# A gated convolution and a quantised feed-forward layer on eight cores: earlier rows, an earlier LayerNorm, a second q buffer and a ring of seven slots

**Profile.** One profiled execution on the slowest core, in us unless ns is written; L12 is line 12 of the kernel. 1 busy time (PEld: TensorE's weight loads), 2 busy tenths in 40 slices (PEclk: granted clock), 3 DMA queues, 4 the chain that ended last, 5 costly groups with the idle time before them and its releaser, 6 DMA issues.

```text
span 3410.8 us, 42015 instructions; the slowest of 8 cores (3367.2 to 3410.8 us)
## 1 busy us (share of the span) xinstructions
PE 3313.3 (97%) x15178; PEld 1504.6 (44%) x15362; DVE 1673.2 (49%) x2860; ACT 739.5 (22%) x860; POOL 166.7 (5%) x294
## 2 busy tenths in 40 slices
PE   4998999999999999999999999999999989999999
PEld 2443444444444444444444444444444434444444
DVE  4772762753653854845845615443434333433343
ACT  1230320321321221212311102212122212121222
POOL 0000000000000000000000000000000000000000
PEclk9998999999999999999999999999999989999999
DMA  7578674685786885895863522736362946363624
GB/s 228 198 237 217 228 240 152 237 203 181 243 190 188 267 232 178 266 209 199 265 167 131 153 99 106 181 120 151 109 155 105 131 116 140 132 142 118 154 99 99
DMA packets 330350, 594.21 MB, mean 174 GB/s; under 512 B 247200, under 2 KB 247200, under 8 KB 277920
## 3 DMA queue, kind: packets, MB, share of 16 engines
q0 software_dynamic: 41472, 302.01, 26.6%
q1 hardware_dynamic: 271392, 163.66, 22.7%
q10 hardware_dynamic: 17280, 125.84, 11.6%
HBM read 453.03 MB, written 79.69 MB: 156 GB/s over the span
## 4 chain that ended last, share of the span: by engine, by line
PE 91%; DMA 3%; SPq 2%; DVE 2%; issue 1%; ACT 0%; DVEq 0%; ACTq 0%; POOLq 0%
PE pb L388 17%; PE pb L405 13%; PE pb L407 13%; PE pb L372 12%; PE pb L374 12%; PE pb L373 12%; PE pb L420 11%; SPq L895 1%; DMA wm<-R 1%; DMA X<-H 1%; DMA X<-q 1%; SPq L886 1%; DMA P<-H 1%; SPq L915 0%; DMA W<-x 0%
## 5 line engine op out<-in xcount | busy, mean ns | idle before, releaser
L372 PE MATMUL pb<-X,R 128*128 128x512 bf16 x2008 | 762.9, 380 | 66.6 <-DMA X<-H 62.8
L405 PE MATMUL pb<-R,X 128*128 128x512 fp8e4 x2048 | 777.7, 380 | 17.7 <-DMA X<-q 17.7
L407 PE MATMUL pb<-R,X 128*128 128x512 fp8e4 x2048 | 777.7, 380 | 0.0
L373 PE MATMUL pb<-X,R 128*128 128x512 bf16 x2008 | 762.7, 380 | 2.1
L374 PE MATMUL pb<-X,R 128*128 128x512 bf16 x2008 | 762.6, 380 | 2.1
L388 PE MATMUL pb<-R,P 128*128 128x512 bf16 x3008 | 661.0, 379 | 3.4
L388 PEld LDWEIGHTS pb<-R,P 128*128 128x128 bf16 x3072 | 300.6, 98 | 362.5
L420 PE MATMUL pb<-R,P 128*128 128x512 fp8e4 x2048 | 443.5, 379 | 1.1 <-DMA P<-H 1.1
L372 PEld LDWEIGHTS pb<-X,R 128*128 128x128 bf16 x2048 | 200.7, 98 | 307.2 <-issue 66.9
L405 PEld LDWEIGHTS pb<-R,X 128*128 128x128 bf16 x2048 | 200.7, 98 | 260.6 <-issue 19.8
L374 PEld LDWEIGHTS pb<-X,R 128*128 128x128 bf16 x2048 | 200.8, 98 | 243.0 <-issue 2.2
(11 more groups left out here) (81 smaller groups left out, 1938.2 us busy)
## 6 DMA issues: line engine op xcount, KB each, us to landing
R<-wm POOLq DMA_DIRECT2D x168, 1024.0 KB, 6.2
R<-wf POOLq DMA_DIRECT2D x96, 1024.0 KB, 5.6
P<-wf ACTq DMA_DIRECT2D x64, 1024.0 KB, 5.6
W<-x SPq DMA_DIRECT2D x64, 512.0 KB, 7.4
E<-wf ACTq DMA_DIRECT2D x32, 1024.0 KB, 5.5
wm<-R POOLq DMA_DIRECT2D x24, 1024.0 KB, 4.8
P<-wm ACTq DMA_DIRECT2D x16, 1024.0 KB, 5.5
xr<-W SPq DMA_DIRECT2D x32, 512.0 KB, 3.2
```

Of the source, the lines that this page charges most:

```text
L372: e.matmul(bank, wh, xh, start=(c == 0), stop=False)
L373: e.matmul(bank, wh, xl, start=False, stop=False)
L405: e.matmul(pb[2 * pr][:], lt, ring8(n0 + j, c * 512, 512), start=(c == 0), stop=(c == 7))
L407: i = e.matmul(pb[2 * pr + 1][:], lt, ring8(n0 + j, 4096 + c * 512, 512), start=(c == 0), stop=(c == 7))
```

**Timings so far.**

| what | value |
|---|---|
| median of 3 runs | 3417.99 us (3396.27 to 3838.35) |
| profiled execution | 3412.32 us |
| its span, slowest core (core 2) | 3410.8 us |
| spans of the eight cores | 3367.2 to 3410.8 us |
| granted TensorE clock of cores 2 and 5 | 0.994 and 1.000 |
| TensorE busy | 3313.3 us, 97% |
| VectorE, ScalarE busy | 1673.2 us (49%), 739.5 us (22%) |
| share of the chain that ended last: TensorE, DMA, SyncE's queue | 91%, 3%, 2% |
| `W<-x`, 512 KB, issue to landing, median | 7.4 us |
| `P<-wm`, 1 MB, issue to landing, median | 5.5 us |

**Computes.**

```python
# per core: x [4096, 1024] float32
h = layernorm(x) @ W_in                      # 1024 -> 4096
a, g = split(h, 2)                           # 2048 each
y = silu(causal_depthwise_conv4(a * sigmoid(g)) + conv_b)
x = x + y @ W_out                            # 2048 -> 1024

def bitlinear(x, w):                         # w quantised to -1, 0, 1 by its mean |w|
    return act_quant(x) @ weight_quant(w)    # rows quantised to 8 bits by their max
n = layernorm(x)
x = x + bitlinear(silu(bitlinear(n, w_gate)) * bitlinear(n, w_up), w_down)   # inner size 4096
```

**Change tried.** Five edits go together. At the start ScalarE issues its first weight piece once the first block of rows has landed and its second once the third has, and the `hi` and `lo` of pieces 0 and 1 stand between the blocks of tile 0's LayerNorm; the loads of rows for later use are issued after the turns of tile 0. Tile 1's LayerNorm runs at groups 3 to 13 of tile 0, all four blocks. The turned q rows have two buffers, the two parts of one half of `X`, with a semaphore each; the turn for G of tile f + 1 is issued ahead of the turns of the products of tile f. The ring has seven slots in the second phase, the two new ones in the other half of `X`.

```diff
+RING2 = 7
+LN1_IN0 = {3: (("S", 0),), 4: (("S", 1),), 5: (("S", 2),), 6: (("S", 3), ("V", 0)), 7: (("N", 0),),
+           9: (("N", 1),), 11: (("N", 2),), 13: (("N", 3),)}
+SQRT2_IN, SQRT2_G, SQRT1_IN, SQRT1_IN0 = 2, 9, 14, 7
...
     for n in range(len(slabs)):
+        m = n % RING if n < 24 * nt else (n - 24 * nt) % RING2
+        slot.append(m)
+        prev.append(last.get(m))
+        last[m] = n
...
-                for step, b in LN1_IN.get(g, ()):
+                for step, b in (LN1_IN if t else LN1_IN0).get(g, ()):
...
-        if t + 1 < nt:
+        if 0 < t < nt - 1:
             plan_n(t + 1, 2)
             plan_n(t + 1, 3)
-        else:
+        elif t:
             jobs.append(("QT", 0))
...
     for f in range(nt):
         for b in range(4):
             w_add("D", f, b)
+        if 0 < f < nt - 1:
+            jobs.append(("QT", f + 1))
         if f == 0:
+            jobs.append(("QT", 1))
             for b in range(4):
                 plan_q(nt - 1, b)
...
-        if f + 1 < nt:
-            jobs.append(("QT", f + 1))
...
     def ring8(n, lo, width):
-        o = (n % RING) * 8192 + lo
-        return R8[:, o:o + width]
+        if slot[n] < RING:
+            o = slot[n] * 8192 + lo
+            return R8[:, o:o + width]
+        o = ((nt - 1) % 2) * 32 * T + (slot[n] - RING) * 8192 + lo
+        return X8[:, o:o + width]
...
-                e.wait_ge(d_qt, 64 * (t + 1))
+                e.wait_ge(d_qt[t % 2], 64 * (t // 2 + 1))
...
-                        lt = X[:, QT0 + c * T + b * 128:QT0 + c * T + b * 128 + 128]
+                        o = QT0 + (t % 2) * 8 * T + c * T + b * 128
+                        lt = X[:, o:o + 128]
...
                     v(e.reciprocal(rr1[:, b - 1:b], rt1[:, b - 1:b]))
                     normalise(0, b - 1)
+                if b in (2, 3):
+                    lo(b - 2)
...
         ln1_first()
-        for i in range(2):
-            lo(i)
...
-                if t + 1 < nt:
+                if 0 < t < nt - 1:
                     normalise(t + 1, 2)
                     normalise(t + 1, 3)
...
-        load_pieces(2)
         for b in range(4):
+            if b < 2:
+                e.wait_ge(d_w[2 * b], 16)
+                load_pieces(b + 1)
             e.wait_ge(v_var1, b + 1)
             e.activation(rt1[:, b:b + 1], va1[:, b:b + 1], AF.Sqrt).then_inc(a_rt1, 1)
+            if b in (1, 2):
+                hi(b - 1)
         load_pieces(3)
-        hi(0)
-        hi(1)
...
-            e.wait_ge(slabs[n - RING][3], slabs[n - RING][4])
+            if prev[n] is None:
+                e.wait_ge(p_pair[3], base[("IN", nt - 1)][3] + 4)
+            else:
+                e.wait_ge(slabs[prev[n]][3], slabs[prev[n]][4])
...
         def load_qt(t):
-            if t:
-                e.wait_ge(p_pair[3], base[("G", t - 1)][3] + 8)
+            if t > 1:
+                e.wait_ge(p_pair[3], base[("G", t - 2)][3] + 8)
             for b in range(4):
                 e.wait_ge(*h_val("q", t, b))
-                dst = bass.AP(X, QT0 + b * 128, [[32 * T, 128], [T, 8], [1, 128]])
-                e.dma_start_transpose(out=dst, in_=rows_of(q_d, t, b)).then_inc(d_qt, 16)
+                dst = bass.AP(X, QT0 + (t % 2) * 8 * T + b * 128, [[32 * T, 128], [T, 8], [1, 128]])
+                e.dma_start_transpose(out=dst, in_=rows_of(q_d, t, b)).then_inc(d_qt[t % 2], 16)
...
-                if t == 0 and b == 0:
-                    w_load(NW - 1)
-                w_load(w_use[("LN1", t, b)] + NW)
+                if t:
+                    w_load(w_use[("LN1", t, b)] + NW)
+                elif b == 3:
+                    for n in range(4, 8 + NW - 4):
+                        w_load(n)
```

More of the change, by code:

```diff
@@ L63 @@
           15: (("N", 1),)}
-SQRT2_IN, SQRT2_G, SQRT1_IN = 2, 9, 14
+LN1_IN0 = {3: (("S", 0),), 4: (("S", 1),), 5: (("S", 2),), 6: (("S", 3), ("V", 0)), 7: (("N", 0),),
+           9: (("N", 1),), 11: (("N", 2),), 13: (("N", 3),)}
+SQRT2_IN, SQRT2_G, SQRT1_IN, SQRT1_IN0 = 2, 9, 14, 7
 class Own:
@@ L147, in build_program @@
     X = A("X", [128, 32 * T], BF16)
+    X8 = X.bitcast(FP8)
     W = A("W", [128, NW * 1024], F32)
@@ L158, in build_program @@
     p_slab = S("p_slab")
-    d_ring = [S("d_ring%d" % i) for i in range(RING)]
+    d_ring = [S("d_ring%d" % i) for i in range(RING2)]
     d_rst = [S("d_rst%d" % i) for i in range(RING)]
@@ L164, in build_program @@
     d_stg = [S("d_stg%d" % i) for i in range(NSTG)]
-    d_const, d_qt = S("d_const"), S("d_qt")
+    d_const, d_qt = S("d_const"), [S("d_qt0"), S("d_qt1")]
     g_const = S("g_const")
@@ L214, in build_program @@
                     slabs.append((kind, t, s, p_pair[3], base[st][3] + 1))
-    fill, per_slot = [], [0] * RING
+    slot, prev, fill, per_slot, last = [], [], [], [0] * RING2, {}
     for n in range(len(slabs)):
+        m = n % RING if n < 24 * nt else (n - 24 * nt) % RING2
+        slot.append(m)
+        prev.append(last.get(m))
+        last[m] = n
         if n < 24:
@@ L219, in build_program @@
         else:
-            per_slot[n % RING] += 16
-            fill.append(per_slot[n % RING])
+            per_slot[m] += 16
+            fill.append(per_slot[m])
     w_use, w_job, h_use = {}, [], {}
@@ L352, in slab_wait @@
             else:
-                e.wait_ge(d_ring[n % RING], fill[n])
+                e.wait_ge(d_ring[slot[n]], fill[n])
         for st in sched:
@@ L462, in ln1 @@
         def ln1(t, slot):
-            for step, b in LN1_IN.get(slot, ()):
+            for step, b in (LN1_IN if t > 1 else LN1_IN0).get(slot, ()):
                 n = w_use[("LN1", t, b)]
@@ L789, in scalar_program @@
                         sqrt(va2, rt2, v_var2, a_rt2, t)
-                    if t + 1 < nt and g == SQRT1_IN:
+                    if t + 1 < nt and g == (SQRT1_IN if t else SQRT1_IN0):
                         sqrt(va1, rt1, v_var1, a_rt1, t + 5)
@@ L847, in gpsimd_program @@
                 src = bass.AP(wf8, (s if kind == "G" else 8 + s) * 128 * 8192, [[8192, 128], [1, 8192]])
-                e.dma_start(out=ring8(n, 0, 8192), in_=src).then_inc(d_ring[n % RING], 16)
+                e.dma_start(out=ring8(n, 0, 8192), in_=src).then_inc(d_ring[slot[n]], 16)
             else:
                 src = bass.AP(wm16, (s if kind == "IN" else 16 + s) * 128 * 4096, [[4096, 128], [1, 4096]])
-                e.dma_start(out=ring16(n, 0, 4096), in_=src).then_inc(d_ring[n % RING], 16)
+                e.dma_start(out=ring16(n, 0, 4096), in_=src).then_inc(d_ring[slot[n]], 16)
     def sync_program(e):
```

**After the run.** Change in run time: -0.66%.

The changed kernel takes 3399.07 us, the median of 17 runs (3380.02 to 3821.26), against 3421.19 us for the kernel before in as many runs. The ratio of the two is 0.9934, with a 95% interval of 0.9908 to 0.9961. So the change gains 0.4 to 0.9%, about 22 us, where 1.4% was forecast. The profiled execution took 3394.83 us, and its slowest core, core 5, 3393.3 us.

A forecast was written before the change was run, and what follows sets the result against it. TensorE was taken to bound the kernel: 3323 us of work plus 40 us of start gives 3363 us, some 6 us more for the slowest core and 1.5 us from span to time give 3371 us, range 3358 to 3392.

The forecast's parts named there:

- a clean core: Whole kernel on a core without the removable waits: 3323 us of work plus 40 us at the start, 3363 us.
- a surcharge for the slowest of eight: Whole kernel: the slowest of the eight cores takes some 6 us more than a clean core.
- the step from span to time: End of the sum: 1.5 us added from the slowest core's span to the kernel's time.
- untouched work: Cleanest core's 3367.2 us less its 44.1 us at the start: 3323.1 us that the change leaves alone.
- 40 us of start: TensorE's wait at the start, 44.1 us on the cleanest core and 46.3 on the slowest, was taken as 40 us.
- Turns without row loads between them: At the start, tile 0's turns with no row loads between them should save another 4 us.
- The wait at the entry to tile 1: Last two blocks, normalised at groups 11 and 13, leave the path behind late weight pieces: 16.5 us shrinks to 0 to 4.
- The 17.7 us at a gate stage: Entry to a gate stage: a second buffer lets the turn issue about 110 us ahead, so 17.7 us goes to 0.
- The seven slots: Ring in the second phase: should bring nothing, as TensorE never waited for a slab there.
- some 6 us of lowered clock behind two waits: Slowest core: about 6 us of lowered granted clock behind its two long gaps, which should go with them.
- a gain of over 2%: Whole kernel: would need a start below 25 us; given a chance of 0.05.
- The strongest way to the other side: Tile 0: turns beside weight-piece stores stall the ring; four 32.28 us stores add 49 us, giving 3420 us; slower 0.02.

**Why the prediction was wrong: the stalls were booked to places and not to the traffic beside the turns.**

The main cause of the measured 0.66% is the start. With the start's edit alone the kernel took 0.9956 of the time before (0.9928 to 0.9984), with all edits 0.9934 (0.9908 to 0.9961). The cores at full clock took 3386.4 us on average for the kernel before (180 spans), 3372.6 us with the start alone (84 spans, timed beside it) and 3370.8 us with everything (104 spans, timed on another occasion): 13.8 of 15.6 us. Some 10.4 us of that is TensorE's first wait, 46.6 us before and 36.2 us after on the average of eight cores. Within the start it is the loads of tile 1's rows, moved from between tile 0's turns (the transposing DMAs that bring normalised rows into `X`) to behind them: put back between, with all else changed, the first wait was 46.1 us again. The other 3.4 us of the start's 13.8 was not traced to a place.

The forecast of 3371 us was the sum of a clean core, a surcharge for the slowest of eight and the step from span to time:

- *A clean core takes 3363 us, by 3323 us of untouched work and 40 us of start.* Right within 4 us: the clean cores took 3359 to 3361 us. The start was the term with the wrong size, 36.2 us on average and not 40. Earlier rows, less the two weight subtractions, were to save 2 us, and VectorE's last block of rows ended 1.5 us earlier, at 31.2 us in place of 32.7. Turns without row loads between them were to save 4 us, and from that block to the first matmul it took 8.9 us less, 5.1 in place of 13.9.
- *The wait at the entry to tile 1, up to 16.5 us, shrinks to 0 to 4.* Right at that place, 0 on every core, but no gain in time was seen: with tile 1's LayerNorm put back the cores at full clock took 3371.1 us on average, against 3370.8 us.
- *The 17.7 us at a gate stage goes to 0.* Right at that place. In the profile of before it stood on one core of eight, with 2.9 us on another; with the whole second phase put back the average core took 3368.6 us, so no gain can be told from the noise.
- *The seven slots bring nothing.* No profile shows a wait on the ring, with five or seven, and nothing contradicts it.
- *1.5 us from span to time.* Right: 3394.83 less 3393.3.
- *The slowest of eight is some 6 us above a clean core.* This step failed, and with it the time. In the profile the slowest core was 34 us above the cleanest, 3393.3 against 3359.1 us, and in the nine runs with all cores at full clock it was 19 to 38 us above 3359.1 us. The forecast had no row for the 6 us: its only such figure, some 6 us of lowered clock behind two waits, was to go with those waits. It took each stall as bound to the place where it was seen, read two cores of eight, and put the entries to later tiles at nothing, where the profile of before already had 7.6 and 3.9 us on two other cores. These waits rose from 11.5 to 72.2 us, summed over the eight cores, while 48.3 us went at the entry to tile 1. Loading the feed-forward pieces at a sixteenth of their bytes, or the ring's slabs, removed them all from the profile and brought the eight cores to 3357.9 to 3361.2 us, or 3358.5 to 3363.3 us. So the stalls come from row turns, ring slabs and weight pieces in flight together, and not from the place of one turn.

One more slip changed nothing: a gain of over 2% was said to need a start below 25 us, which leaves out the forecast's own 6 us; with them it is 19 us.

The strongest way to the other side, turns spread in tile 0 that stall its ring, did not come about. The turns of tile 1 at groups 7 to 13, two groups apart, held their queue for 16 to 22 us; behind the last pieces they held it for 51 to 64 us.

The page of before had one more warning: in the chain of its slowest core one store of 1 MB took 32.28 us where 4.8 us is the median of 24. A reader could have asked then what else would be caught by the same delay at other places.

Open stays why the stall strikes three cores at tile 3 and leaves others of the same program clean, and whether it arises in a core's own DMA engines or in the memory that the cores share: both thinning runs thinned the traffic of all eight cores, and none changed one core alone. It is more than a longer queue, as in a stalled stretch each packet of the turns' queue took about 0.18 us, against 0.05 us on a core that did not stall. The Trainium skill, page "DMA: Bandwidth & Descriptors", section "Queues, rings and completion order", says that each DMA engine goes round its queues one packet at a time. The traces agree as far as they reach: in a stretch with such a stall 1 MB slabs of another queue took 18.9 us to land, where 6.9 us is the median, together with the turns. They do not show the packets' order.

**What to carry to other kernels.**

Before booking a wait as the gain of an edit, ask whether its cause is a late issue or a slow transfer. Here, where transfers took several times their median, moving one tile's turns earlier removed its wait and gained no time, and moving those of all later tiles earlier made the average core 21 us slower. Order what shares the DMA engines: transfers that the next matmul needs first, loads with slack behind them, which took 10 us off the first wait here. Read the waits of every core before summing, for the time is that of the slowest. Judge edits against rare stalls by the spans of all cores of many runs, not by the slowest core of one profile.

**What the runs showed of the hardware that was not expected.**

- Transposing DMAs slow down much in company. The turn of one tile, eight transposes of 256 KB, held its queue for 11 to 16 us with the ring's loads cut to a sixteenth, 16 to 18 us in the changed kernel once no pieces were left to load (tile 7), and 83 and 92 us on cores 5 and 7 at tile 3. The Trainium skill, page "Advanced Engine Details and Errata", section "X-Bar Transpose (TRN2)", calls such transfers as fast as ordinary ones, at 350 to 400 GB/s. Here the best case is 2 MB in 11 us of the queue, about 190 GB/s, and the stalled one of core 5 is 2 MB in 83 us, about 25 GB/s. For a place like this, with other transfers beside them, the measurement decides; transposes with nothing beside them were not run.
- The four turns of tile 1, 20.7 us apart beside the making of the slabs, cost 16 to 22 us in all. With all turns of later tiles moved into IN, four turns 10 us apart or closer cost 62 to 105 us at tile 2, beside ring slabs and feed-forward pieces, but 20 to 25 us at tile 7, where no pieces are left to load. So the traffic beside them counts; what the spacing alone does was not run.
- During a wait of TensorE of 18 to 24 us the granted clock fell to its lower level, 1.2 GHz. On core 5, which waited from 784 to 802.6 us, it was 1.00 up to 785 us, 0.50 from 788 to 806 us and 1.00 again from 808 us, so the first 5 us of matmuls after the wait ran at the lower level too. Cores 5 and 7 had 0.68 and 0.69 on average from 780 to 800 us, and core 4, which did not wait, stayed at 1.00.
